# Expert rows sent once and handed from the lower to the higher expert, with the output written by the second pass

## The chip, the cores and the metric

The kernel runs on one core of one Trainium2 chip. The metric is the device time of one execution in microseconds (us), lower is better; several runs are taken and their median is given. The engines are TensorE (PE), VectorE (DVE), ScalarE (ACT), GpSimd (POOL) and SyncE (SP). SP, ACT and POOL also issue DMA transfers, each from a queue of its own.

## What is computed

The input `x` is 2 x 2048 tokens of 128 channels, in float32. First comes a linear attention with a residual, then a mixture of experts with a residual: 8 experts of hidden size 256, two chosen for each of the 4096 tokens, and one shared expert that every token passes.

```python
x = x + _layernorm(attn(_layernorm(x), ...))        # per batch: A = 128x128 matrix, out = xn @ A + bias
# expert layer, on xt = _layernorm(x)
logits = xt @ gate_w.T
_, idx = top_k(logits + beta, 2)
probs = sigmoid(take_along_axis(logits, idx))       # one weight for each of the two experts
eo = (silu(xt @ gate_proj_w[e]) * (xt @ up_proj_w[e])) @ down_proj_w[e]
combined = sum over the two chosen experts of probs * eo
shared_out = (silu(xt @ shared_gate_w) * (xt @ shared_up_w)) @ shared_down_w
x = x + _layernorm(combined + shared_out)
```

## The kernel before

All work is on tiles of 128 tokens. Four tiles are a step (`G = 4`), and there are 8 steps. The program of each engine is written out by hand with semaphores, so that each engine works strictly in its own order.

**Routing stage.** After the attention's matrices are built, a loop over the 8 steps does, for step i: TensorE computes the attention output of step i + 2 (`attention`), transposes the normalised rows (`rows_T`), multiplies them with the router weights (`logits`), counts places with a matmul over the mask of chosen experts (`prefix`), and computes the shared expert of step i - 1 (`shared`) and its down product of step i - 3 (`shared_down`, into `yshT`). VectorE forms the residual `x1` (L804) and its statistics, normalises it into `src` (`normalise`, L823), picks two experts (`choose`, starting with `lgb`, L834), and works out for each token and each of its two experts a row number in the DRAM array `expert_rows` (`places`). GpSimd computes the inverse square roots (`powers`, L508) and issues the scatters (`scatter`, L516), eight a step: each writes 128 rows of 132 floats (the normalised token, where its result goes, and its weight). So every token is written twice, once for each of its experts. ScalarE does squares for the attention's layernorm (L591), copies (`xT_copy`, L598), `second_rows` (L607), tanh, silu, and centres the down weights.

**Tables.** Each expert has a region of `expert_rows`. Its rows are cut into slots of 128, rounded up, so at most 71 slots are needed (`SLOTS`), some of which are empty. VectorE makes a table of the first row and the expert of each slot. The first 12 slots are planned after five of the eight steps (`EARLY = 5`), so that they can be loaded before routing is over; the sync queue loads the others when all rows have been scattered and the ends of the regions are padded (L411).

**Expert slots.** For each slot: the sync queue loads its 128 rows into `rowt` (L392); TensorE transposes them (`row_T`, L1254); ScalarE copies the transpose to `xTr` (L682). ScalarE copies the gate half and VectorE the up half of the slot's expert weights to `wcur` (L692, L1012), three slots ahead. TensorE does gate and up (L1275), ScalarE the silu (L699), VectorE the product (L1026), TensorE the down product (L1290), one slot later, VectorE scales it with the token's weight into `eo` (L1038), and GpSimd scatters it to `expert_results` (L535), where each token has a row for its first and one for its second expert.

**End stage.** When all results have landed, the sync queue and the scalar queue read both arrays back (L425, L722), 8 transfers each. TensorE adds them and the shared part in PSUM (L1312, L1322, L1326), ScalarE squares, GpSimd or VectorE form the factor, VectorE computes the output (L1074), and the sync queue writes it (L428).

## Time and profile before

| | us |
|---|---|
| median of 3 runs | 261.87 |
| lowest, highest | 259.3, 269.81 |
| the profiled execution, its own time | 260.25 |
| its span, first to last instruction | 258.3 |
| mean granted TensorE clock | 0.938 |
| busy: TensorE, VectorE, ScalarE, GpSimd | 225.7, 160.7, 133.0, 170.3 |

The rows quoted below are of that profiled execution. L12 is line 12 of the kernel. "x8" is a count of instructions. "idle before" is how long the engine stood still ahead of a group, and "<-" names what ended that wait; "issue" is time in which it waited for nothing that the profile shows. A matmul of float32 appears as two instructions. The granted clock is 1.00 when TensorE runs at full speed. GB/s counts what the core's DMA engines moved.

### The profile page before, as it was taken

Reading aid. Unit: us, or ns where it says so; the run is one execution under the profiler, and the core shown is the slowest. Engines: PE = TensorE matmul, PEld = TensorE weight load, DVE = VectorE, ACT = ScalarE, POOL = GpSimd, SP = SyncE. Lnnn points to the kernel's source line nnn. Section 1 sums busy time; section 2 is a strip of 40 time slices with the busy share of each in tenths; the row PEclk is TensorE's granted clock in tenths of the full one; section 3 lists DMA queues with packets and bytes.
Section 4 is the critical chain, followed back from the end, with each engine's and each line's share of the span. In section 5 each row is a group of like instructions: output and inputs, shape, how many; then the busy total and the mean of one; then the engine's idle time right before and its main releaser. Section 6 shows DMA issues by size and latency. Waiting matters only on the chain.

```text
span 258.3 us, 5941 instructions
## 1 busy us (share of the span) xinstructions
PE 225.7 (87%) x1466; PEld 177.6 (69%) x1466; DVE 160.7 (62%) x729; ACT 133.0 (52%) x495; POOL 170.3 (66%) x216
## 2 busy tenths in 40 slices
PE   8879775969987959995899999999999999989980
PEld 3758563445443515441899999999999999979340
DVE  4874986647493957587356566665656666631595
ACT  2955691455554432554265565655556565511771
POOL 7963757886878787877465765776766667670630
PEclk9995997799999895999799999999999999999996
DMA  6797001110111111363113333332333333116973
GB/s 172 205 347 188 0 21 54 42 55 31 52 44 42 55 42 52 94 154 111 44 53 95 94 87 91 91 95 76 96 93 80 88 88 96 46 29 203 397 255 123
DMA packets 28316, 26.34 MB, mean 102 GB/s; under 512 B 7015, under 2 KB 22260, under 8 KB 28289
## 3 DMA queue, kind: packets, MB, share of 16 engines
q1 hardware_dynamic: 22448, 15.38, 21.8%
q0 software_dynamic: 4320, 8.53, 10.2%
q10 hardware_dynamic: 1520, 2.10, 2.2%
q8 instruction: 13, 0.21, 0.3%
q14 instruction: 15, 0.11, 0.1%
HBM read 14.77 MB, written 11.68 MB: 102 GB/s over the span
## 4 chain that ended last, share of the span: by engine, by line
PE 54%; POOL 14%; DVE 12%; issue 10%; DMA 5%; ACT 3%; DVEq 1%; POOLq 0%; ACTq 0%
PE bank L1275 21%; PE bank L1290 10%; POOL expert_rows L516 7%; PE bank L1206 6%; POOL rstd L508 3%; PE bank L1103 3%; POOL expert_results L535 3%; PE bank L1179 3%; PE bank L1254 2%; DMA xnT<-expert_results 2%; PE bank L1218 2%; DVE X L1074 2%; PE bank L1140 2%; PE bank L1115 1%; DMA X<-n_L_attn_in_sequence_bwc 1%
## 5 line engine op out<-in xcount | busy, mean ns | idle before, releaser
L535 POOL DMA_INDIRECT expert_results<-eo,rowt x71 | 69.6, 981 | 36.3 <-issue 24.5
L1275 PE MATMUL bank<-xTr,wcur 128*128 128x128 f32 x568 | 76.7, 279 | 4.4 <-DVE wcur L1012 4.4
L516 POOL DMA_INDIRECT expert_rows<-src,slot x64 | 62.5, 976 | 21.8 <-issue 17.1
L1275 PEld LDWEIGHTS bank<-xTr,wcur 128*128 128x128 f32 x568 | 70.7, 196 | 5.2 <-issue 5.2
L1026 DVE TENSOR_TENSOR work<-work,bank 128x256 f32<-128x256 f32 x71 | 29.9, 421 | 38.0 <-ACT work L699 35.4
L699 ACT ACTIVATE work<-bank 128x256 f32<-128x256 f32 x71 | 27.1, 382 | 44.9 <-PE bank L1275 44.9
L1290 PE MATMUL bank<-down,work 128*128 x284 | 43.6, 276 | 0.6 <-DVE work L1026 0.6
L1290 PEld LDWEIGHTS bank<-down,work 128*128 128x128 f32 x284 | 37.3, 191 | 1.1 <-issue 1.1
L1206 PE MATMUL bank<-xT,gu_f 128*128 128x512 f32 x64 | 33.4, 654 | 0.0
L692 ACT ACTIVATE wcur<-gu_f 128x256 f32 x71 | 29.5, 418 | 4.0 <-issue 4.0
L1038 DVE TENSOR_SCALAR eo<-bank,rowt 128x128 f32<-128x128 f32 x71 | 24.4, 343 | 0.6 <-PE bank L1290 0.6
L1012 DVE COPY wcur<-gu_f 128x256 f32 x71 | 21.3, 303 | 5.1 <-issue 5.1
L1206 PEld LDWEIGHTS bank<-xT,gu_f 128*128 128x128 f32 x64 | 12.5, 213 | 10.3 <-issue 9.8
L1254 PE MATMUL bank<-ident,rowt 128*128 128x128 f32 x71 | 19.3, 275 | 0.0
L682 ACT ACTIVATE xTr<-bank 128x128 f32<-128x128 f32 x71 | 19.2, 272 | 0.0
L823 DVE TENSOR_SCALAR src<-x,mv,rstd 128x128 f32<-128x128 f32 x32 | 9.6, 364 | 14.7 <-POOL rstd L508 11.3
L508 POOL TENSOR_TENSOR rstd<-vpe,mhalf 128x8 f32<-128x8 f32 (+1 forms) x10 | 14.0, 1405 | 5.7 <-DVE vpe L797 3.4
L613 ACT ACTIVATE silT<-bank 128x512 f32<-128x512 f32 x16 | 9.5, 591 | 11.4 <-PE bank L1206 11.4
L1179 PEld LDWEIGHTS bank<-gwT,xT 128*128 128x128 f32 x64 | 9.0, 213 | 8.0 <-ACT xT L598 7.4
L1172 PE MATMUL bank<-ident,src 128*128 128x128 f32 x32 | 7.8, 326 | 6.6 <-DVE src L823 6.4
L567 ACT ACTIVATE xn_all<-X,shift,rstd 128x128 f32<-128x128 f32 x32 | 12.7, 483 | 0.7 <-POOL shift L474 0.7
L1103 PE MATMUL bank<-xn_all 128*128 128x128 f32 x64 | 12.4, 298 | 0.7 <-ACT xn_all L567 0.7
(181 smaller groups left out, 349.7 us busy)
## 6 DMA issues: line engine op xcount, KB each, us to landing
rowt<-expert_rows SPq DMA_DIRECT2D x71, 66.0 KB, 1.9
X<-n_L_attn_in_sequence_bwc SPq DMA_DIRECT2D x8, 256.0 KB, 3.8
X<-expert_results SPq DMA_DIRECT2D x8, 256.0 KB, 6.6
xnT<-expert_results ACTq DMA_DIRECT2D x8, 256.0 KB, 7.4
out<-X SPq DMA_DIRECT2D x7, 256.0 KB, 2.7
expert_results<-eo,rowt POOLq DMA_INDIRECT x71, 2.3
gu_f<-in_L_ffn_gate_proj_w SPq DMA_DIRECT2D x1, 1024.0 KB, 7.3
gu_f<-in_L_ffn_up_proj_w SPq DMA_DIRECT2D x1, 1024.0 KB, 9.9
```

The costliest lines, as they stand in the source:

```text
L508: ins = nc.gpsimd.tensor_tensor(rstd[u][:, lo:hi, :], vpe[u][:, lo:hi, :], mhalf[:, lo:hi, :], ALU.pow)
L516: nc.gpsimd.indirect_dma_start(rows_d, bass.IndirectOffsetOnAxis(ap=slot[i % SRC][:, n // TOPK, n % TOPK:n % TOPK + 1], axis=0), src[i % S ...
L535: nc.gpsimd.indirect_dma_start(res_d, bass.IndirectOffsetOnAxis(ap=rowt[v][:, P:P + 1].bitcast(U32), axis=0), eo[v][:], None, bounds_check ...
L692: nc.scalar.activation(wcur[v % COPIES][:, 0:M], gu_f[:, bass.ds(e, 1), 0:M].rearrange("p a m -> p (a m)"), ACT.Copy).then_inc(gate_cur, 1)
L699: nc.scalar.activation(sgate[v % 2], gu_ps[v % 3][:, 0:M], ACT.Silu).then_inc(slot_silu, 1)
L1012: nc.vector.tensor_copy(wcur[v % COPIES][:, M:2 * M], gu_f[:, bass.ds(e, 1), M:2 * M].rearrange("p a m -> p (a m)")).then_inc(up_cur, 1)
L1026: nc.vector.tensor_tensor(hid[v % 4], sgate[v % 2], gu_ps[v % 3][:, M:2 * M], ALU.mult).then_inc(slot_hid, 1)
L1038: nc.vector.tensor_scalar(eo[w][:], y_ps[w % 2], rowt[w][:, P + 1:P + 2], None, ALU.mult).then_inc(eo_done, 1)
L1206: last = mm(ps[:, :], gu_f[:, E, at:at + P], xT[i % 2][:], start=True, stop=True)
L1254: nc.tensor.transpose(rowT_ps[v % 2][:, 0:P], rowt[v][:, 0:P], ident[:]).then_inc(rowT_tr, 1)
L1275: last = mm(gu_ps[v % 3][:, n * P:(n + 1) * P], wcur[v % COPIES][:, n * P:(n + 1) * P], xTr[v % 4][:], start=True, stop=True)
L1290: last = mm(y_ps[w % 2], hid[w % 4][:, a * P:(a + 1) * P], down[:, e, a, :], start=a == 0, stop=a == MC - 1)
```

## The change

1. **A token is sent once.** The two chosen experts of a token are sorted by number. A row now has 388 floats: the normalised token `XN`, a partial sum `PS`, the residual `X1`, two weights `W0` and `W1`, the row of the second pass `DEST` and the token's number `ID`. It is scattered to the region of its lower expert, four scatters a step instead of eight.
2. **Two passes.** There are 16 regions, 8 for the lower and 8 for the higher expert. The first pass has 38 slots, the second 38, 76 in all. A slot of the first pass adds its weighted result to `PS` in the row, and GpSimd scatters the whole row of 388 floats to `DEST`. A slot of the second pass adds its result, ScalarE squares the sum, VectorE forms the factor for six slots at a time with ten linked operations (`factors`, `BATCH = 6`) and computes the output (`result`), and GpSimd scatters 128 floats a row straight to the output. The whole end stage is gone.
3. **The shared result travels in `PS`.** `shared_down` now gives rows rather than their transpose, for all 8 steps, ahead of the first slot; the scatter of step i waits for it and stands three steps later in GpSimd's order, those of the last three steps behind the loop.
4. **Normalising** the residual moves from VectorE (`normalise`) to ScalarE (`row_norm`, four activations a step); `second_rows` goes. `row_norm(i)` is in front of the silus and squares of its iteration, in step 0 in front of `squares(2)`. GpSimd computes a negated mean and a shift for it.
5. **The slots' pipeline** is deeper: 24 row buffers (16 of them are the `src` of the first steps), 6 weight copies made four slots ahead, one PSUM bank for each of 8 slots, the down product three slots behind. Gate halves are copied by ScalarE, up halves by VectorE, as before. VectorE and ScalarE have their slots written out instead of a loop.
6. **Waits of the second pass.** A table `need_i` says how many slots of the first pass must have landed before each load; GpSimd counts the landed ones (`first_landed`), three stores behind, and the sync queue reads the number and waits. The table's twelve parts (`second_part`) run on VectorE in the first 12 slots.
7. 14 padding writes, of 128 rows of 388 floats, instead of 8 of 132.

```diff
-    ROW = P + 4
-    EMPTY_REGION = E * REGION
+    XN, PS, X1 = 0, P, 2 * P
+    W0, W1, DEST, ID = 3 * P, 3 * P + 1, 3 * P + 2, 3 * P + 3
+    ROW = 3 * P + 4
+    ALL_ROWS = 2 * E * REGION
     UNROLL = 12
-    SLOTS = (TOPK * T + E * (P - 1)) // P
-    TURNS = -(-SLOTS // UNROLL)
+    FIRST = (T + (E - 1) * (P - 1)) // P
+    SECOND = FIRST
+    SLOTS = FIRST + SECOND
...
+            for e in (*range(E - 1), *range(E + 1, 2 * E)):
+                row = sp.snap(pad_at[e], min_val=0, max_val=ALL_ROWS)
                 sp.dma_start(rows_d[bass.ds(row, P), :], empty_row[:]).then_inc(pads_out, 16)
...
+            for u in range(STEPS):
+                sp.wait_ge(rows_out[u], SENT)
+            sp.wait_ge(empty_out, 32)
+            sp.wait_ge(pads_out, 16 * 2 * (E - 1))
+            for r in range(UNROLL, SLOTS):
+                if r % UNROLL == 0:
+                    if (r // UNROLL + 1) * UNROLL > FIRST:
+                        sp.wait_ge(second_tables, 1)
+                    sp.reg_load(first_row[0:length(r // UNROLL)], row_i[0:1, group(r // UNROLL)])
+                if r >= FIRST:
+                    b = r - FIRST
+                    sp.wait_ge(first_landed, sp.value_load(need_i[0:1, b:b + 1], min_val=UNROLL, max_val=FIRST))
+                load(r)
...
             def scatter(i):
-                for n in range(G * TOPK):
+                gp.wait_ge(src_done, i + 1)
+                gp.wait_ge(ysh_done, i + 1)
+                for n in range(G):
                     nc.gpsimd.indirect_dma_start(
+                        rows_d, bass.IndirectOffsetOnAxis(ap=slot[i][:, n:n + 1], axis=0),
+                        src[i][:, n, :], None).then_inc(rows_out[i], 16)
...
+                if i >= 3:
+                    scatter(i - 3)
+            for i in range(STEPS - 3, STEPS):
                 scatter(i)
...
+            def landed(r):
+                gp.wait_ge(store_out[ring(r)], 16 * (r // RING + 1))
+                gp.sem_inc(first_landed, 1)
+
+            for r in range(FIRST):
+                gp.wait_ge(first_done, r + 1)
+                nc.gpsimd.indirect_dma_start(
+                    rows_d, bass.IndirectOffsetOnAxis(ap=rowt[ring(r)][:, DEST:DEST + 1].bitcast(U32), axis=0),
+                    rowt[ring(r)][:, :], None, bounds_check=ALL_ROWS - 1, oob_is_err=False
+                ).then_inc(store_out[ring(r)], 16)
+                if r >= 3:
+                    landed(r - 3)
+            for r in range(FIRST - 3, FIRST):
+                landed(r)
+            for r in range(FIRST, SLOTS):
+                gp.wait_ge(out_done, r - FIRST + 1)
+                nc.gpsimd.indirect_dma_start(
+                    out_rows, bass.IndirectOffsetOnAxis(ap=rowt[ring(r)][:, ID:ID + 1].bitcast(U32), axis=0),
+                    rowt[ring(r)][:, PS:PS + P], None, bounds_check=T - 1, oob_is_err=False
+                ).then_inc(store_out[ring(r)], 16)
...
+            def row_norm(i):
+                act.wait_ge(rstd3_done, i + 1)
+                for n in range(G):
+                    nc.scalar.activation(src[i][:, n, XN:XN + P], src[i][:, n, X1:X1 + P], ACT.Identity,
+                                         bias=shift3[i % 2][:, n:n + 1], scale=rstd[i % 2][:, 0, n:n + 1]).then_inc(xt_done, 1)
...
             squares(1)
             normalise(5, 0, G)
+            row_norm(0)
             squares(2)
             xT_copy(0)
-            second_rows(0)
             tanh(0)
...
             for i in range(1, STEPS):
+                row_norm(i)
                 if i >= 2:
                     for a in range(MC):
                         silu(i - 2, a)
...
+            def first_sum(r):
+                row = rowt[ring(r)]
+                nc.vector.scalar_tensor_tensor(out=row[:, PS:PS + P], in0=slot_ps[r % 8][:, 0:C], scalar=row[:, W0:W0 + 1],
+                                               in1=row[:, PS:PS + P], op0=ALU.mult, op1=ALU.add).then_inc(first_done, 1)
...
+            def result(b):
+                if b % BATCH == 0:
+                    factors(b, min(b + BATCH, SECOND))
+                row = rowt[ring(FIRST + b)]
+                nc.vector.scalar_tensor_tensor(out=row[:, PS:PS + P], in0=row[:, PS:PS + P], scalar=rstd4[:, b:b + 1],
+                                               in1=row[:, X1:X1 + P], op0=ALU.mult, op1=ALU.add).then_inc(out_done, 1)
...
+                lag = BEHIND + BATCH + 1
+                if r - lag >= FIRST and r < SLOTS + BEHIND + 1:
+                    result(r - lag - FIRST)
+            for r in range(SLOTS + BEHIND + 1):
+                routed(r)
+            for b in range(SLOTS + BEHIND + 1 - (BEHIND + BATCH + 1) - FIRST, SECOND):
+                result(b)
...
             pe.wait_ge(x1_done, STEPS * G)
             pe.wait_ge(place_c, STEPS * 3)
-            pe.wait_ge(early_tables, 1)
+            shared_down(STEPS - 3)
+            shared_down(STEPS - 2)
+            shared_down(STEPS - 1)
+            pe.wait_ge(down_c, 2 * (E + 1))
             load_experts(0)
-            row_T(0, 0)
-            row_T(0, 1)
-
-            shared_down(DIRECT - 1)
-            pe.wait_ge(down_c, 2 * (E + 1))
-            pe.wait_ge(hid_done, STEPS * MC)
-            for r in range(SLOTS + 1):
+            for r in range(BEHIND):
+                row_T(r)
+            for r in range(SLOTS + BEHIND):
                 routed(r)
```

## Rows read from the trace of the kernel before

**Rows 1.** Stretches: us, busy (count) by engine, granted clock, DMA share, GB/s.

```profile
57.00:105.00 48.00, 40.97 (x153) 21.15 (x154) 33.14 (x193) 21.01 (x73) 37.90 (x37) 0.89 0.14 46
...
128.00:226.90 98.90, 98.90 (x885) 98.50 (x884) 61.07 (x203) 57.73 (x203) 65.72 (x67) 1.00 0.32 83
226.90:258.30 31.40, 22.42 (x126) 15.80 (x124) 15.84 (x61) 12.21 (x72) 10.31 (x14) 0.93 0.58 206
```

**Rows 2.** Waits of VectorE, 128 to 226 us: total us, times, longest.

```profile
DVE work L1026 <- ACT work L699: 31.8, 59, 1.2
...
DVE work L1026 <- PE bank L1290: 2.7, 4, 0.8
```

**Rows 3.** Groups by line: count, busy us, mean ns, idle before, releasers.

```profile
L1275 PE MATMUL bank<-xTr,wcur 128*128 128x128 f32 x568 | 76.7, 279 | 4.4 <-DVE wcur L1012 4.4
...
L535 POOL DMA_INDIRECT expert_results<-eo,rowt x71 | 69.6, 981 | 36.3 <-issue 24.5 <-DVE eo L1038 11.8
L516 POOL DMA_INDIRECT expert_rows<-src,slot x64 | 62.5, 976 | 21.8 <-issue 17.1 <-DVE slot L868 4.3 <-DVE vpe L797 0.3
...
L567 ACT ACTIVATE xn_all<-X,shift,rstd 128x128 f32<-128x128 f32 x32 | 12.7, 483 | 0.7 <-POOL shift L474 0.7
```

**Rows 4.** Timeline of one routing step: start us, us, engine, line, idle before.

```profile
92.90 1.67 POOL L508 TENSOR_TENSOR rstd<-vpe,mhalf 128x8 f32<-128x8 f32 x1
94.61 1.28 DVE L823 TENSOR_SCALAR src<-x,mv,rstd 128x128 f32<-128x128 f32 x4 [2.99 <-POOL rstd L508]
```

**Rows 5.** Timeline at the last slot.

```profile
226.91 1.06 PE L1275 MATMUL bank<-xTr,wcur 128*128 128x128 f32 x8
```

**Rows 6.** Chain that ended last: start us, us, what.

```profile
37.03 1.14 ACT work L591 x8
...
109.26 1.82 PE bank L1218 x4
111.40 6.13 PE bank L1206 x14
...
231.15 2.38 DMA expert_results<-eo,rowt
```

**Rows 7.** Timeline: xT of steps 0, 1; lgb of steps 2, 3, 7.

```profile
28.66 0.60 ACT L598 ACTIVATE xT<-bank 128x512 f32<-128x512 f32 x1 [0.21 <-PE bank L1172]
...
38.05 0.61 ACT L598 ACTIVATE xT<-bank 128x512 f32<-128x512 f32 x1
...
55.18 0.19 DVE L834 TENSOR_TENSOR lgb<-bank,beta_bc 128x32 f32<-128x32 f32 x1 [1.43 <-PE bank L1179]
...
64.29 0.19 DVE L834 TENSOR_TENSOR lgb<-bank,beta_bc 128x32 f32<-128x32 f32 x1 [1.32 <-PE bank L1179]
...
109.29 0.19 DVE L834 TENSOR_TENSOR lgb<-bank,beta_bc 128x32 f32<-128x32 f32 x1 [1.74 <-PE bank L1179]
```

**Rows 8.** Timeline: early loads on the sync queue, first matmuls of slot 0.

```profile
106.16 6.13 SPq L392 DMA_DIRECT2D rowt<-expert_rows  x12
...
123.81 1.93 PE L1275 MATMUL bank<-xTr,wcur 128*128 128x128 f32 x8 [4.36 <-DVE wcur L1012]
```

**Rows 9.** DMA: GB/s of 40 slices; issues with KB each and us to landing.

```profile
GB/s 172 205 347 188 0 21 54 42 55 31 52 44 42 55 42 52 94 154 111 44 53 95 94 87 91 91 95 76 96 93 80 88 88 96 46 29 203 397 255 123
...
rowt<-expert_rows SPq DMA_DIRECT2D x71, 66.0 KB, 1.9
X<-n_L_attn_in_sequence_bwc SPq DMA_DIRECT2D x8, 256.0 KB, 3.8
...
expert_results<-eo,rowt POOLq DMA_INDIRECT x71, 2.3
```

**Rows 10.** Timeline of VectorE in the end stage.

```profile
252.06 1.13 DVE L1074 SCALAR_TENSOR_TENSOR X<-bank,rstd,x 128x128 f32<-128x128 f32 x4
...
254.54 0.16 DVE L1061 RECIPROCAL guess<-root 128x2 f32<-128x2 f32 x1
254.73 0.16 DVE L1063 TENSOR_TENSOR guess<-guess 128x2 f32<-128x2 f32 x1
```

More of the change, by code:

```diff
@@ L337, in after, with ring, group, length @@
                 eng.wait_ge(s, value)
-        def slots(body, lag, eng):
-            for v in range(UNROLL):
-                body(0, v)
-            with eng.Fori(1, TURNS - 1) as j:
-                for v in range(UNROLL):
-                    body(j, v)
-            for r in range((TURNS - 1) * UNROLL, SLOTS + lag):
-                body(r // UNROLL, r % UNROLL)
-        def uses(v):
-            return len(range(v, SLOTS, UNROLL))
-        def unit_at(j, v):
-            return j + v // UNROLL, v % UNROLL
+        def ring(r):
+            return r % RING
+        def uses(v):
+            return len(range(v, SLOTS, RING))
+        def group(j):
+            return slice(j * UNROLL, min((j + 1) * UNROLL, SLOTS))
+        def length(j):
+            return min(UNROLL, SLOTS - j * UNROLL)
+        def wait_tables(eng, j):
+            if j == 0:
+                eng.wait_ge(early_tables, 1)
+            else:
+                eng.wait_ge(expert_table, 1)
+            if (j + 1) * UNROLL > FIRST:
+                eng.wait_ge(second_tables, 1)
         def tiles(t, s):
@@ L394, in loads, with load @@
-            def loads(j, n):
-                sp.reg_load(first_row[0:n], row_i[0:1, bass.ds(j * UNROLL, n)])
-                for v in range(n):
-                    load(j, v)
-            sp.wait_ge(early_tables, 1)
-            for u in range(SRC):
-                sp.wait_ge(rows_out[u], SENT * len(range(u, EARLY, SRC)))
-            loads(0, UNROLL)
-            pad_at = [sp.alloc_register(f"pad_at{e}") for e in range(E)]
+            def load(r):
+                after(sp, store_out[ring(r)], r // RING * 16)
+                row = sp.snap(first_row[r % UNROLL], min_val=0, max_val=ALL_ROWS)
+                sp.dma_start(rowt[ring(r)][:, :], rows_d[bass.ds(row, P), :]).then_inc(row_in[ring(r)], 16)
@@ L431, in _ @@
+            for v in range(RING):
+                sp.wait_ge(store_out[v], 16 * uses(v))
         @block.gpsimd
@@ L964, in _ @@
             xnT_copy(4)
-            normalise(0)
             residual(1)
@@ L1215, in shared_down @@
                 pe.wait_ge(xT_sb, min(i + 4, STEPS))
-                after(pe, ysh_done, i)
-                for a in range(MC):
-                    last = mm(ysh_ps[:, :], down[:, E, a, :], hT[i][a], start=a == 0, stop=a == MC - 1)
+                if i != STEPS - 2:
+                    after(pe, ysh_done, i)
+                for n in range(G):
+                    for a in range(MC):
+                        last = mm(ysh_ps[i][:, n * P:(n + 1) * P], hT[i][a][:, n * P:(n + 1) * P], down[:, E, a, :],
+                                  start=a == 0, stop=a == MC - 1)
                 last.then_inc(ysh_mm, 1)
```

581 lines of the change are left out of this document (260 added, 321 removed).

## Prediction

> **What bounds the kernel now.** I read the table by stretch first. The kernel has three stages: routing until about 105 us, the expert slots from 124 to 230 us, and an end stage. Among the slots TensorE is busy for all of 98.9 us, at a granted clock of 1.00, that is at 2.4 GHz [rows 1]. The 885 matmuls of that stretch are 13 a slot (8 of L1275, 1 of L1254, 4 of L1290), so 68.1 slots pass in 98.9 us: 1.453 us a slot, and TensorE alone sets it. Every other engine has room there: VectorE waits 31.8 + 2.7 us in those 68 slots, 0.51 us in each [rows 2].
>
> Then the timeline of the routing stage. From the third step on GpSimd sets the pace. The eight scatters of one step are each about 0.98 us with some 0.30 us ahead (17.1 us over 58 of them) [rows 3]; with a power of 1.67 us a step takes it 11.8 us. VectorE then sits 2.99 us idle until that power is there [rows 4]. TensorE is busy for 41 of 48 us and is granted only 0.89 there [rows 1].
>
> Last the chain that ended last. The final slot's first matmul starts at 226.91 [rows 5], the last result has landed at 231.15 + 2.38 = 233.5 us [rows 6], and only then are both result arrays read back, added, normalised and written, until 258.3. From that matmul to the end it is 31.4 us [rows 1], none of it beside slots.
>
> **The change, part by part.** All times are set against this profiled execution: span 258.3 us, time 260.25, so 1.95 us lie around the span. The median of the runs shown is 261.87, 1.6 us above it; 2% either way is about what a measurement of this kernel can tell from no change.
>
> *More slots.* Each pass needs (4096 + 7 x 127) / 128 = 38 slots, so 76 in place of 71. Matmuls a slot stay 13. Five slots more: 5 x 1.453 = **+7.3 us**.
>
> *Routing.* GpSimd now issues 4 scatters a step: 4 x 1.27 + 1.67 + two small operations of 0.2 = 7.2 us, so it stops being the pace. What comes next is TensorE with ScalarE. In the interval between the third and fourth lgb, before the scatters had pushed anything back, a step took 64.29 - 55.18 = 9.1 us [rows 7]; the mean over the five intervals from there is (109.29 - 55.18) / 5 = 10.8. But the normalising moves from VectorE to ScalarE: four activations of about 0.40 us (12.7 us for 32 of L567 [rows 3]), 1.6 us a step. Later most of it falls into ScalarE's waits for matmuls. I take 9.5 us a step, so the five steps give back 5 x (10.8 - 9.5) = 6.5 us.
> It is not hidden at the front. In step 0 the new activations, and behind them the squares of attention step 2 (1.14 us), stand ahead of the copy of xT at 28.66 (before, the squares ran before the normalised rows were there); that is +1.8 us. In step 1 ScalarE was busy right up to its squares at 37.03, so the copy of 38.05 comes later by 1.8 + 1.6 = 3.4 us [rows 6, 7]. From there to the third lgb the work is serial on TensorE (batch 1's chain, shared gate and up of step 0), so it passes through, 3.6 us with a link more. Routing ends 6.5 - 3.6 = 2.9 us earlier, the last lgb at 106.4.
> Behind routing all eight shared results must be in the rows before they are scattered. Two more shared down products, 1.82 us each [rows 6], stand ahead of slot 0, and the last needs the copy of the one before. After the last lgb: 8.2 us to the end of the shared gate and up (111.40 + 6.13 - 109.29) [rows 6, 7], 3 x 1.82 and 0.7 us for that copy, 14.4 us; then on ScalarE 0.7 us of copy, some 0.8 us of register load, four weight copies in 1.3 and a row's copy. 106.4 + 17.6 = 124.0 against 123.81 now: **+0.2 us**. So what GpSimd gives is spent before slot 0. Two slots at half clock, as now (1.93 us for the first eight matmuls against 1.06 for those of the last slot [rows 5, 8]), I leave in.
>
> *Rows of 1552 bytes in place of 528.* No row here shows such a scatter. Bounds for GpSimd's part: below, the same 0.98 us, since the rows of 528 bytes (L516) and 512 bytes (L535) cost 976 and 981 ns [rows 3]; above, by bytes, 0.98 x 2.94 = 2.9 us. I take the lower, because equal counts of rows cost equally. Landing: 2.3 us now for 66 KB; 256 KB of X take 3.8 [rows 9], so 3 to 4 for 199 KB.
> The Trainium skill (DMA: Bandwidth & Descriptors, "Anatomy of one DMA — SWDGE (gpsimd) path") gives a transfer about 2.0 us plus bytes at 436 GB/s; by it 199 KB would land in 2.5 us, and the sum would be the same. The trace's 1.9 and 2.3 us for 66 KB stand on either side of its 2.15.
>
> *The wait for slot 12.* Slots 0 to 11 need scatters of steps 0 to 4 only. Step 4's now waits for its shared result (about 109), so the early loads start at 116.6 instead of 106.16 [rows 8]; row 0 is there by 119.5, ahead of its need. Loads from 12 on wait for everything: scatters of steps 5 to 7, which GpSimd ends at about 132.4 and which land at 135, and 14 padding writes of that width (8 narrow ones now). Bytes between 116.6 and then: (12 + 12 + 14) x 199 KB = 7.6 MB. The highest slice of the page moved 397 GB/s, the densest of the inputs 347 [rows 9]; at 370 GB/s 20.5 us, until 137. Load 12 lands at 140, and TensorE, in order, comes to that row's transpose at 139.4, with all later matmuls queued behind it: **+1.0 us** (0 to 8). Were there no 12 early slots as cover, it would be 16.
>
> *Among the slots.* TensorE needs the same. ScalarE gets a square and its accumulator read (0.3 us) in the second pass, within its waits. VectorE works 1.453 - 0.51 = 0.94 us a slot. In the first pass it gets twelve small table parts, 4.7 us over 12 slots, against 6.1 us of room: nothing. In the second it gets one more multiply-add (0.28, four in 1.13) and a sixth of ten linked operations at 0.20 (0.33) [rows 10]: 1.55 us, 0.10 over the slot's time, for 28 slots. The lag of 2.8 us stays within the three slots that TensorE runs ahead, so it costs no slot, but the end comes later: **+2.5 us** (0 to 4). The second pass's loads wait until the rows of lower experts have landed. With the router's choices for these inputs the tightest is slot 48, which needs 30 stored slots, 14 slots ahead of its load's use; that hides it, and the sync queue's extra register load too.
>
> *The end.* The read-back, adds and last layernorm are gone. From the last slot's first matmul: hidden after 1.9 us; VectorE's last four turns 2.1; ten links 2.0; one result 0.35; GpSimd starts store 30 at 6.5. Eight stores remain, seven pitches of 1.30 = 9.1, and the last lands 2.4 later: 18.0, with 0.1 to the end 18.1, against 31.4 now: **-13.3 us**. GpSimd has caught up by then: its last scatter of the first pass and its first of the second are ten slots apart.
>
> Sum: +7.3 + 0.2 + 1.0 + 2.5 - 13.3 = **-2.3 us**; span 256.0, time 256.0 + 1.95 = **258.0 us**, 0.9% below the profiled 260.25.
>
> **The rivals.**
> *More of it hidden: 253.5.* If the detour at the front of routing is absorbed (GpSimd's long pauses between 46 and 105 gone, TensorE holds 2.4 GHz where it now has 0.89), or VectorE keeps up and slot 12 does not wait, 3.4 or 3.5 us less: 254.5; both, 251. For it: TensorE's matmuls cost half as much at full clock. Against it: the order of ScalarE's work is fixed.
> *GpSimd becomes the bound by the wide rows: 271.* Place: the 38 stores of the first pass. They start at 132.4, and the load of slot 48 needs 30 of them landed, with 5 us for two transfers, at 190.7: up to 1.78 us a store costs nothing. At 2.2 us it costs 30 x 0.42 = 12.6 us. It would have to be more than 0.4 us dearer than the 1.27 + 0.1 that I take; the two equal prices of 512 and 528 bytes speak against it.
> *The transfers choke before slot 12: 265.* If the rows move as among the slots now (the loads and scatters there keep the engines 0.32 busy at 83 GB/s [rows 1], 260 GB/s at full), 7.6 MB take 29 us: the load lands at 148.5 and costs 9 in place of 1 us, minus what VectorE's lag then gets back: 265. Against it: wider rows ran at 347 to 397.
> *GpSimd and VectorE block each other: 263.* In the second pass a result has both inputs in on-chip memory. If each holds GpSimd's store back for its 0.35 us, a store takes 1.30 + 0.35, 0.2 over the slot time, 28 times: 5.5 us at the end. The scatters beside the copies L1012 now show no such time: all 71 average 981 ns [rows 3].
> The Trainium skill (SBUF — State Buffer, "SBUF: two separate sides") says that VectorE with two SBUF inputs and GpSimd hold a shared port pair exclusively; that is this rival.
>
> **How the numbers follow.** Forecast 0.38, own range 255 to 261; more hidden 0.31; GpSimd by width 0.14; choke 0.12; blocking 0.05. The range 251 to 268 leaves out the far case of wide rows and little else. Faster by over 2% is below 255: 0.8 of the rival of that sign and a quarter of the forecast's spread, 0.35. Slower: 0.14 + 0.12 and part of blocking, 0.27. Within 2%: 0.38.
>
> **What would show it.** Steps of about 9.5 us between lgb operations and the last near 106; slot 0 near 124; 76 slots at 1.45; row 12's transpose with at most a few us of wait; GpSimd's 0.98 us for the wide rows; 18 to 21 us from the last slot's first matmul to the end. The prediction is wrong if wide stores cost GpSimd over 1.8 us, if TensorE pauses in the first pass after slot 12, or if routing ends by 103 us.

## The result, and the profile after

| | before | after |
|---|---|---|
| median, us | 261.83 (258.77 to 269.81, 10 runs) | 277.13 (275.24 to 279.31, 10 runs) |
| profiled execution: time, span, us | 260.25, 258.3 | 276.2, 274.5 |
| mean granted clock | 0.938 | 0.88 |

The ratio is 1.062, with a 95% interval of 1.056 to 1.068: slower, where 258.0 and a range of 251 to 268 had been forecast. Some executions of either kernel ran some per cent longer at a lower clock; every ratio here leaves them out and the medians may hold them, so small differences are read from the ratios. The prediction's own marks say where to look: the last lgb, the first matmuls of the first and the last slot, the end.

| mark, us of the profiled execution | forecast | measured |
|---|---|---|
| last lgb | 106.4 | 105.8 |
| slot 0, first eight matmuls | 124.0 | 123.93 |
| from there to the last slot's first matmul | 111.4 | 122.4 |
| from there to the last store's landing | 20.5 | 20.2 |
| from there to the end of the span | 0.1 | 8.0 |

The second row is the same mark as in before, 123.81 [rows 8]; the third was 103.1 there (226.91 - 123.81 [rows 5, 8]), to which five slots add 7.3 and the wait for slot 12 a forecast 1.0. So two stretches hold the whole miss of 18.5 us: 11.0 among the slots and 7.9 behind the last store.

Stretches of after, with the columns of [rows 1]: us, busy (count) by engine, granted clock, DMA share, GB/s.

```profile
57.00:105.00 48.00, 42.87 (x236) 27.13 (x234) 33.38 (x205) 30.52 (x108) 24.76 (x29) 1.00 0.16 59
123.20:149.00 25.80, 15.61 (x120) 15.42 (x120) 10.74 (x36) 9.67 (x35) 12.99 (x14) 0.77 0.91 308
149.00:203.00 54.00, 54.00 (x479) 54.00 (x478) 34.14 (x114) 31.93 (x116) 31.68 (x32) 0.98 0.83 254
...
245.00:274.50 29.50, 4.46 (x38) 4.08 (x36) 10.76 (x50) 3.48 (x17) 14.66 (x15) 0.64 0.09 29
```

The first pass from 149 on is as forecast, TensorE busy for all of it. The second line is not: 10 of 26 us idle beside DMA engines at 0.91. The timeline of TensorE there:

```profile
136.55 0.27 PE L1291 MATMUL bank<-ident,src 128*128 128x128 f32 x1
136.66 0.61 PE L1322 MATMUL bank<-down,work 128*128 x4
137.11 1.06 PE L1310 MATMUL bank<-xTr,wcur 128*128 128x128 f32 x8
147.63 0.47 PE L1291 MATMUL bank<-ident,src 128*128 128x128 f32 x1 [9.46 <-DMA src<-expert_rows]
147.89 1.13 PE L1322 MATMUL bank<-down,work 128*128 x4
148.82 1.92 PE L1310 MATMUL bank<-xTr,wcur 128*128 128x128 f32 x8
```

The transpose of row 12 waits 9.46 us for its load, and the matmuls behind it run at half clock (1.92 in place of 1.06). The sync queue in the same time, from the timeline, and what it waits for between 100 and 150 us:

```profile
116.88 4.15 SPq L391 DMA_DIRECT2D rowt<-expert_rows  x8
121.22 2.93 SPq L391 DMA_DIRECT2D src<-expert_rows  x4
125.85 11.99 SPq L406 DMA_DIRECT2D expert_rows<-empty_row  x14
145.13 5.10 SPq L391 DMA_DIRECT2D src<-expert_rows  x10
```

```profile
SPq L395 <- DMA expert_rows<-src,slot: 15.7, 2, 8.7
SPq L412 <- DMA expert_rows<-empty_row: 5.9, 1, 5.9
```

The 14 padding writes go out from 125.85 to 137.84, the last lands at 144.1, and load 12 is issued at 145.13. Stretches of 4 us there:

```profile
116.00:120.00 4.00, 3.22 (x29) 3.06 (x29) 2.56 (x10) 1.19 (x2) 1.92 (x2) 1.00 0.52 125
...
124.00:128.00 4.00, 4.00 (x24) 4.00 (x25) 0.92 (x4) 1.56 (x8) 3.08 (x4) 0.65 1.05 396
...
136.00:140.00 4.00, 2.17 (x20) 1.97 (x18) 2.46 (x9) 1.40 (x5) 1.27 (x2) 1.00 1.08 358
140.00:144.00 4.00, 0.00 (x0) 0.00 (x0) 0.44 (x2) 0.00 (x0) 1.97 (x2) 0.56 0.67 242
```

In the second pass the pitch of the slots is 1.45 us but for the places where VectorE runs the factors. VectorE and TensorE at one of them, two timelines:

```profile
206.88 0.34 DVE L1070 SCALAR_TENSOR_TENSOR src<-bank,src 128x128 f32<-128x128 f32 x1
207.14 0.16 DVE L1052 TENSOR_SCALAR vpe<-sumsq 128x6 f32<-128x6 f32 x1
...
208.95 0.17 DVE L1061 SCALAR_TENSOR_TENSOR rstd<-ratio,rstd 128x6 f32<-128x6 f32 x1
209.15 0.35 DVE L1077 SCALAR_TENSOR_TENSOR src<-src,rstd 128x128 f32<-128x128 f32 x1
209.42 0.42 DVE L1084 TENSOR_TENSOR work<-work,bank 128x256 f32<-128x256 f32 x1
...
210.47 0.41 DVE L1084 TENSOR_TENSOR work<-work,bank 128x256 f32<-128x256 f32 x1
```

```profile
209.18 1.06 PE L1310 MATMUL bank<-xTr,wcur 128*128 128x128 f32 x8
210.45 0.30 PE L1291 MATMUL bank<-ident,rowt 128*128 128x128 f32 x1 [0.21 <-DVE src L1070]
...
211.20 1.06 PE L1310 MATMUL bank<-xTr,wcur 128*128 128x128 f32 x8
```

Ten linked operations hold VectorE for 2.0 us, the slot takes 2.02, and there are four such places, 2.6 us over 1.45 a slot in all. Behind the lump VectorE catches up: its turn for a slot (product, copy, sum, result) is 1.05 us, from 209.42 to 210.47. In before it had 0.51 us a slot to spare and no such lump [rows 2].

The wide rows cost GpSimd nothing. Groups by line, beside 976 and 981 ns in [rows 3]:

```profile
L513 POOL DMA_INDIRECT expert_rows<-src,slot x32 | 31.4, 982 | 23.2 <-ACT src L619 15.5 <-issue 6.7 <-ACT src L609 0.9
L546 POOL DMA_INDIRECT out<-src x26 | 26.1, 1002 | 24.6 <-DVE src L1077 20.9 <-issue 3.1 <-DVE rowt L1077 0.6
L536 POOL DMA_INDIRECT expert_rows<-src x22 | 21.8, 992 | 10.3 <-issue 4.5 <-DVE src L1065 3.4 <-DMA expert_rows<-src 1.6
```

Last the end of the chain that ended last, and of GpSimd's timeline:

```profile
257.54 1.35 POOLq L67
259.20 0.98 POOL out L546
...
264.35 0.98 POOL out L546
```

GpSimd's last store ends at 265.34 and lands at 266.5. The span goes on to 274.47. What fills it is in neither view: in the trace's own records engines have a DRAIN at the end of the program, and the span ends 0.2 us behind the last of them, before and after. After, the sync engine's ends at 266.87, GpSimd's at 274.24, 8.90 us behind its last store. Before, GpSimd's ended 7.86 us behind its last instruction too, at 256.07, and the sync engine's at 258.05: it was covered by the output's writes.

### The profile page after: what moved, and what is told of

Same layout as the page of the kernel before. It is cut to its first block, busy times and chain, and to the rows that moved or that the text cites. A ratio compares the mean times of both kernels' runs of the same rounds, so it can differ in the third digit from the quotient of the medians.

```text
span 274.5 us, 6160 instructions
## 1 busy us (share of the span) xinstructions
PE 220.4 (80%) x1527; PEld 186.5 (68%) x1527; DVE 169.0 (62%) x795; ACT 145.5 (53%) x541; POOL 142.6 (52%) x197
## 4 chain that ended last, share of the span: by engine, by line
PE 49%; DVE 13%; SPq 9%; ACT 9%; issue 7%; DMA 6%; POOL 4%; POOLq 1%; DVEq 0%
PE bank L1310 18%; PE bank L1322 9%; PE bank L1234 5%; PE bank L1207 3%; SPq L406 3%; ACT work L592 3%; DMA expert_rows<-empty_row 3%; PE bank L1291 3%; PE bank L1168 2%; PE bank L1248 2%; ACT src L609 2%; SPq L391 2%; POOL out L546 2%; PE bank L1131 2%; PE bank L1143 2%
## 5 line engine op out<-in xcount | busy, mean ns | idle before, releaser
L1310 PE MATMUL bank<-xTr,wcur 128*128 128x128 f32 x608 | 82.5, 280 | 0.7 <-ACT xTr L684 0.7
L1310 PEld LDWEIGHTS bank<-xTr,wcur 128*128 128x128 f32 x608 | 76.2, 197 | 0.9 <-ACT xTr L684 0.9
L513 POOL DMA_INDIRECT expert_rows<-src,slot x32 | 31.4, 982 | 23.2 <-ACT src L619 15.5
L546 POOL DMA_INDIRECT out<-src x26 | 26.1, 1002 | 24.6 <-DVE src L1077 20.9
L696 ACT ACTIVATE wcur<-gu_f 128x256 f32 x76 | 31.4, 417 | 5.4 <-issue 5.2
L536 POOL DMA_INDIRECT expert_rows<-src x22 | 21.8, 992 | 10.3 <-issue 4.5
L684 ACT ACTIVATE xTr<-bank 128x128 f32<-128x128 f32 x76 | 20.5, 272 | 8.9 <-PE bank L1291 8.9
L536 POOL DMA_INDIRECT expert_rows<-rowt x16 | 15.8, 987 | 17.2 <-DVE rowt L1065 11.0
L1291 PE MATMUL bank<-ident,src 128*128 128x128 f32 x48 | 13.4, 280 | 9.9 <-DMA src<-expert_rows 9.5
L546 POOL DMA_INDIRECT out<-rowt x12 | 11.9, 994 | 5.2 <-DVE rowt L1077 3.1
L1291 PEld LDWEIGHTS bank<-ident,src 128*128 128x128 f32 x48 | 7.0, 146 | 10.4 <-DMA src<-expert_rows 9.7
L609 ACT ACTIVATE src<-src,shift,rstd 128x128 f32<-128x128 f32 x32 | 13.1, 479 | 1.1 <-POOL shift L505 1.1
```

The lines of the kernel that those rows point to most:

```text
L513: nc.gpsimd.indirect_dma_start(rows_d, bass.IndirectOffsetOnAxis(ap=slot[i][:, n:n + 1], axis=0), src[i][:, n, :], None).then_inc(rows_out ...
L536: nc.gpsimd.indirect_dma_start(rows_d, bass.IndirectOffsetOnAxis(ap=rowt[ring(r)][:, DEST:DEST + 1].bitcast(U32), axis=0), rowt[ring(r)][: ...
L546: nc.gpsimd.indirect_dma_start(out_rows, bass.IndirectOffsetOnAxis(ap=rowt[ring(r)][:, ID:ID + 1].bitcast(U32), axis=0), rowt[ring(r)][:, ...
L684: nc.scalar.activation(xTr[r % 6][:], slot_ps[r % 8][:, 0:P], ACT.Copy).then_inc(xTr_done, 1)
L696: nc.scalar.activation(wcur[r % COPIES][:, at:at + M], gu_f[:, bass.ds(e, 1), at:at + M].rearrange("p a m -> p (a m)"), ACT.Copy).then_inc ...
L1291: nc.tensor.transpose(slot_ps[r % 8][:, 0:P], rowt[ring(r)][:, XN:XN + P], ident[:]).then_inc(rowT_tr, 1)
```

## The experiments

Theory: (a) the padding writes' backlog before slot 12 is 10 us of the miss; (b) VectorE's factors are 2 to 3 us; (c) GpSimd's drain is 7.4 us, from the end of the sync engine's to the end of its own; the detour at the front of routing is a fourth candidate. Medians are compared with after's 277.1 and with the kernel before, run beside each.

**All padding first.**

```diff
+            pad_at = [sp.alloc_register(f"pad_at{e}") for e in range(TOPK * E)]
+            sp.wait_ge(pad_ready, 1)
+            sp.reg_load(pad_at, pad_row[0:1, 0:TOPK * E])
+            for e in (*range(E - 1), *range(E + 1, 2 * E)):
+                row = sp.snap(pad_at[e], min_val=0, max_val=ALL_ROWS)
+                sp.dma_start(rows_d[bass.ds(row, P), :], empty_row[:]).then_inc(pads_out, 16)
             sp.wait_ge(early_tables, 1)
             for u in range(EARLY):
                 sp.wait_ge(rows_out[u], SENT)
```

> The 14 padding writes go ahead of the early loads on the sync queue, into the time (109 to 116 us) in which that queue now waits for the scatters of step 4; nothing else changes. Theory (the padding writes stand in the way of load 12, by their 2.8 MB and by their place in the queue): load 12 then waits only for the scatters of steps 5 to 7, which GpSimd ends at 132.4, so it is issued near 135.5 and TensorE's 9.46 us at 147.6 shrink to 1 us or less, and no slot runs at half clock there: 8.5 to 10.5 us less, 267 to 269 against 277. Rival (the transfers choke as a whole, whoever is first: the early loads and late scatters now compete with the rest of the padding): load 12 lands near 143, 4 to 5 us less, 272.

270.7 us (1.038 of before, 1.031 to 1.046). No wait at slot 12 at all, but the 14 writes hold the early loads back, and TensorE waits for row 0 instead:

```profile
111.69 8.63 SPq L398 DMA_DIRECT2D expert_rows<-empty_row  x14
123.19 4.34 SPq L391 DMA_DIRECT2D rowt<-expert_rows  x8
```

```profile
PE bank L1291 <- DMA rowt<-expert_rows: 6.9, 2, 6.2
```

Slot 0 comes at 128.78, 4.85 us later: the stall at slot 12 with the half-clock matmuls behind it was 11.2 us, less that is 6.3, and 6.4 was measured. The place is right, the move only half a cure.

**Six first, eight behind.** The same block cut in two.

> Six of the 14 padding writes go ahead of the early loads on the sync queue, eight stay behind them. In the run with all 14 ahead the wait at slot 12 was gone but slot 0 came 4.9 us later. Theory (the sync queue stands idle from 110 to 115.7, which is room for six): slot 0 at 124 to 125 as in the changed kernel, and load 12 limited by the scatters of steps 5 to 7, issued near 136, so the wait at slot 12 is 0 to 2 us instead of 9.5: 8 to 10 us under 277, 267 to 269. Rival (eight padding writes of 194 KB beside twelve loads and twelve scatters still fill the DMA engines): a wait of 4 us or more at slot 12, 271 to 273.

275.9 us (1.054; 1.048 to 1.061), worse than both theories had it. Slot 0 comes 2.8 us later than in after (routing alone ended 2.3 later in this execution), TensorE still waits 7.0 us for row 12, as the rival had it, and now the sync queue waits for the scatters, not the padding:

```profile
SPq L418 <- DMA expert_rows<-src,slot: 9.7, 2, 6.8
```

GpSimd issued the last scatter at 133.7, and it landed at 142.5, 8.8 us later, where the median one of after takes 2.8 us. So the order of the sync queue alone does not explain it. The reading that is left, and that the next run tests: any 194 KB write in this stretch lengthens the backlog in front of what load 12 needs.

**Seven ahead, seven out of the stretch.** The padding of the first half's regions goes ahead of the early loads, that of the second half's is issued among the first pass's loads. `pad(e)` is one padding write.

```diff
+            for e in range(E - 1):
+                pad(e)
...
-            sp.wait_ge(pads_out, 16 * 2 * (E - 1))
+            sp.wait_ge(pads_out, 16 * (E - 1))
...
+                if FIRST - 8 <= r < FIRST - 1:
+                    pad(E + 1 + r - (FIRST - 8))
+                if r == FIRST:
+                    sp.wait_ge(pads_out, 16 * 2 * (E - 1))
```

> Only the seven padding writes of the first half's regions are ahead of slot 12 (issued before the early loads); the seven of the second half are issued among the first pass's loads 30 to 36, and only loads from 38 on wait for them. Theory (a backlog in the DMA engines: between 124 and 140 us they move 347 to 396 GB/s, so each 199 KB write in that stretch delays the last scatter's landing and load 12 by 0.5 us; seven taken out altogether and seven moved ahead leave 28 transfers, 5.6 MB, behind 117 us, 15 us): the scatters of step 7 land near 136, the wait at slot 12 is 0 to 1.5 us in place of 9.5, slot 0 at most 1 us later: 267 to 269 against 277. Rival (the software DMAs land late because GpSimd's queue is served slowly, whatever the padding): still 4 us or more at slot 12, 271 or more.

266.98 us (1.027; 1.022 to 1.032): 10.1 us less than after, 9.2 by the two ratios. Slot 0 is at 123.00, and of the 9.46 us this is left:

```profile
138.51 0.33 PE L1299 MATMUL bank<-ident,src 128*128 128x128 f32 x1 [0.72 <-DMA src<-expert_rows]
```

(a) is shown, and with the size it was given.

**Fewer linked operations.** The first run, on the kernel after, was meant to have five of the ten in `factors`. Its edit takes eight of them out, both refinements of the inverse root, so two are left and the output's last layernorm is only rough; it serves for the time alone. The second, on top of the run with six padding writes first, has eight and computes the factor in full. Its edit:

```diff
-                link(nc.vector.tensor_tensor(t, t, v, ALU.mult))
-                link(nc.vector.tensor_scalar(q, t, 0.375, -1.25, ALU.mult, ALU.add))
-                link(nc.vector.tensor_tensor(q, q, t, ALU.mult))
-                link(nc.vector.scalar_tensor_tensor(out=y, in0=q, scalar=1.875, in1=y, op0=ALU.add, op1=ALU.mult))
+                link(nc.vector.scalar_tensor_tensor(out=t, in0=t, scalar=-0.5, in1=v, op0=ALU.mult, op1=ALU.mult))
+                link(nc.vector.scalar_tensor_tensor(out=y, in0=t, scalar=1.5, in1=y, op0=ALU.add, op1=ALU.mult))
```

> VectorE's ten linked operations per six results are cut to five: the second refinement of the inverse root is left out, so the last layernorm's scale is only good to some 1e-3. Theory (VectorE is over the slot's time in the second pass, so each of its six groups costs half a slot and the last two lie open at the end): 5 x 0.2 us less per group, six groups and the tail: 1.5 to 4 us less, 273 to 275.5. Rival (the pause of TensorE in each group comes from elsewhere, register loads or ScalarE): within 0.5 us of 277.

> The same, and the second refinement in the factors as a plain Newton step: eight linked operations in place of ten, with the same result to some 1e-6. VectorE theory (0.2 us for each linked operation, six groups in the slots, two after them): 1.5 to 2.5 us less than the run with only the padding split, 265 to 267; if VectorE is not the bound, the same time as that run.

Two: 273.0 us (1.043; 1.033 to 1.054), 4.1 less, and not one slot of the second pass is over 1.45 (208.74, 210.19, 211.63 where after has 209.18, 211.20). From the last slot to the end it is 26.6 in place of 28.1: eight operations at 0.20 us are 1.6. Eight: 274.4 (1.050) against 275.9 (1.054), 1.5 less. (b) is shown.

**GpSimd late in the kernel before.**

```diff
+            gp.wait_ge(sum_done, UNITS)
+            nc.gpsimd.memset(mhalf[:, 0, 0:1], -0.5)
```

> The kernel before, with one more GpSimd instruction at its end: a memset of one column that waits for the last sum of VectorE (about 3 us ahead of the end). Theory (GpSimd's drain at the end of the program lasts 7.5 to 9 us from GpSimd's last instruction, whatever that is; before it lay beside the output's writes): the drain now starts near 255.5 and ends near 263.5, span and time 5 to 6 us longer, 267. Rival (the drain waits for software DMAs, long done here): no change, 261.9.

267.0 us (1.023; 1.016 to 1.030). One memset of 0.1 us costs 2.3%, 6 us; the profiled span is 6.2 longer. The memset is GpSimd's last line in the timeline, and the span is 264.5:

```profile
256.32 0.10 POOL L550 MEMSET mhalf<- 128x1 f32 x1 [7.78 <-DVE X L1076]
```

Its drain ends at 264.26, 7.84 behind. So the drain alone explains an exposed end, and not this change's stores.

**What the drain's length goes by.** Small programs with n indirect DMAs of 128 rows of 512 bytes, one execution of each.

> A small program of its own, which computes nothing of the reference: zeros are written to the output by the sync queue, VectorE then spends some 20 us on memsets, and GpSimd ends with one memset. No software DMA. It measures GpSimd's drain at the end. If the drain is a fixed price of having used software DMAs, it takes 0.2 us here (as the drain at the start of the program, 0.17); if it is a fixed price of any program's end, 7.8 us as in the kernel before with a late memset.

> The same small program with one indirect DMA of 128 rows on GpSimd, 20 us or so ahead of GpSimd's last memset and long landed. If a software DMA anywhere makes the end dear: 7.8 us from the memset to the end of the drain. If the price grows with their number (71 and 64 in the kernel before): well under 1 us.

> The small program (none of the reference's work) with 16 indirect DMAs of 128 rows, one at a time, each waited for, then a memset on GpSimd. With 0 and 1 such DMAs GpSimd's last drain took 0.18 and 0.27 us. If the drain grows with the number of software DMAs issued (7.6 us after 108 or 135 of them): 0.9 to 1.6 us. If it is the same for any number over a few: 7.6 us. If it depends on how they are waited for or on what else the program does: under 0.3 us.

> The same with 108 indirect DMAs, as many as the changed kernel issues. Growth with their number: 7 to 8 us between the last GpSimd instruction and the end of its drain, as in the changed kernel. If it is under 1 us, the drain's length comes from something else than the number of software DMAs.

> The small program (none of the reference's work) with 135 indirect DMAs, as many as the kernel before issues, whose last drain ended only 7.85 us behind its last GpSimd instruction, where the line through the small programs gives 0.2 + 135 x 0.082 = 11.2. If the line holds for any number: 11.2 us. If there is a ceiling (the drain's work is on at most some 90 to 110 entries): 7.9 to 9.1 us.

```
n                    0     1     16     108    135
last drain, us     0.18  0.27   1.50   9.03   2.00
```

Neither "a fixed price of software DMAs" nor "a fixed price of the end" holds: 0.18 us and 0.082 us for each. The last value breaks the line, and the timeline of that run shows why. Before its 114th DMA, GpSimd pauses once:

```profile
290.39 0.96 POOL L68 DMA_INDIRECT out<-Z,row  x1 [1.53 <-DMA out<-Z,row]
294.46 0.97 POOL L68 DMA_INDIRECT out<-Z,row  x1 [3.11 <-issue]
```

Steps are 2.5 us, this one 4.07. Behind the pause come 22 more, and 0.18 + 22 x 0.082 = 1.98, as if something were cleared there and the count began anew. But the kernel before, with 135 too, pauses at its 114th as well. The result that this scatter waits for is done at 200.56, and it starts 1.8 us later, where 0.8 us is usual when GpSimd is free:

```profile
200.22 0.34 DVE L1038 TENSOR_SCALAR eo<-bank,rowt 128x128 f32<-128x128 f32 x1
202.38 0.98 POOL L535 DMA_INDIRECT expert_results<-eo,rowt  x1 [1.43 <-DVE eo L1038]
```

Its drain is 7.86 us all the same, which fits neither the line (11.2) nor a count from the pause (2.0). With the late memset it is the same, the pause and 7.84. What the pause does, and what the drain counts beyond it, stays open.

**A drain where GpSimd is idle.** One instruction between its first-pass and second-pass stores, in the kernel after.

```diff
             for r in range(FIRST - 3, FIRST):
                 landed(r)
+            nc.gpsimd.drain()
```

> The changed kernel with one more GpSimd instruction, a drain, between its last store of the first pass and its first of the second, where GpSimd stands idle for 12.8 us (196.5 to 210.3). Theory (a drain costs 0.2 us and 0.08 us for each software DMA issued since the one before it: 0.18, 0.27, 1.50, 9.03 us after 0, 1, 16, 108 in the small programs): the drain in the middle takes 5 to 6 us after 70 software DMAs, hidden, and the last one 3.3 us after the remaining 38 in place of 8.9: 5.6 us less, 271.5 against 277.1. Rival (the price at the end counts all of the program's software DMAs, whatever was drained in between): no change, 277.

272.8 us (1.045; 1.039 to 1.052), 4.3 us less than after. In the records the middle drain takes 5.79 us after 70 software DMAs, beside the 12.9 us in which GpSimd waits anyway, and the last one ends 3.16 us behind the last store, after 38 (the line gives 5.9 and 3.3). The profiled span, 271.5, is only 2.9 us under after's although 5.7 are gone at the end: slot 12's wait and VectorE are as before, and routing came 1.4 us later in this execution (slot 0 at 125.34). (c) is shown: what is drained earlier is not drained at the end.

**The front of routing.** Steps 0 and 1 normalised on VectorE again, `row_norm(i)` on ScalarE only from i = 2.

> The rows of steps 0 and 1 are normalised on VectorE again, those of steps 2 to 7 stay on ScalarE. Theory (the detour at the front is the four activations and what stands ahead of them in ScalarE's order): the third lgb comes at 56 to 57 in place of 61.8, the last at 101 in place of 105.8, the end 4 to 5 us earlier, 272 to 273. Rival (the lower granted clock up to 57 us, 0.73 against 0.88, is what costs, and not the order): the lgb come 1 us earlier at most, 276. Third possibility: routing ends 5 us earlier but slot 12 waits for the same padding writes, which all follow the last count, so all of it still passes on.

276.8 us (1.058; 1.046 to 1.070), nothing gained. The third lgb is at 60.75 (61.78 in after, 58.83 and 60.35 in the runs with padding first and with short factors, which have the same front as after). Of the two expectations the rival's is met (1 us, 276). What differs from before is the clock too. From 28 to 57 us, before, then after, then this run, then the run with all padding first:

```profile
28.00:57.00 29.00, 21.06 (x117) 14.56 (x117) 19.42 (x118) 16.92 (x67) 20.75 (x23) 0.88 0.11 35
```

```profile
28.00:57.00 29.00, 23.04 (x103) 17.60 (x102) 15.89 (x96) 16.61 (x63) 6.84 (x12) 0.65 0.00 0
```

```profile
28.00:57.00 29.00, 23.52 (x105) 17.62 (x105) 18.07 (x104) 14.34 (x56) 6.77 (x11) 0.65 0.00 0
```

```profile
28.00:57.00 29.00, 21.77 (x108) 14.35 (x108) 15.62 (x96) 17.00 (x70) 5.44 (x9) 0.82 0.00 0
```

The copy of xT of step 0 comes at 30.54 with the activations gone and at 30.68 with them: ScalarE's squares in front of it then wait for matmuls at half clock. The last line puts a size to the clock: the same front as after's, granted 0.82 in place of 0.65, has its third lgb 3.65 us behind before's (58.83 against 55.18) in place of 6.6. So some 3 us of the 6.6 go with the clock; that the rest is the order's, which was forecast at 3.6, is not shown, since leaving the activations out moved 1.0. Nor does an earlier third lgb bring an earlier end of routing: in the run with all padding first TensorE was granted 0.50 from 62 to 66 us, the next step took 12.3 us in place of 9.4, and the last lgb came at 105.77, as in after. In the nine other runs with this front it lies between 105.2 and 108.8, a spread that hides a gain of 1 us.

**All that helped together.** Seven and seven padding writes, eight linked operations, a group's six results in four turns of VectorE instead of six; without and with the middle drain.

> The same with eight linked operations in the factors in place of ten, and the six results of a group issued in four turns (1, 2, 2, 1) in place of six. This is the best version in sight. Expected from the parts: 1.5 to 2.5 us for the eight linked operations and about 1 us for the earlier results at the end, 264 to 266.5, still 1 to 2% over the kernel before at 261.8, since five more slots (7.3 us) and GpSimd's drain at the end (7.4 us) remain. If it comes under 262, one of those two is not what it seems.

> All that helped together: seven padding writes ahead of the early loads and seven among the first pass's loads, eight linked operations, the results of a group in four turns, and the drain between the passes. From 266.2 (the same without the drain) less 5.6: 260.5 to 261, level with the kernel before at 261.8 or half a per cent under it. By the rival theory of the drain: 266.

Without the drain 266.25 us (1.018; 1.013 to 1.023), by the ratio 2.4 us under the seven-and-seven run (1.027), where the eight operations alone brought 1.5. What the earlier results brought, nothing or up to 1 us, is not told apart by these runs. With it 260.56 us over 12 runs, against 260.69 of before: 0.996, 0.992 to 1.001, no difference. In its timeline GpSimd's pause that holds the drain, and no wait for row 12 in TensorE's (slots 9, 10 and 11 at 140.64, 142.09 and 143.81):

```profile
191.83 0.98 POOL L544 DMA_INDIRECT expert_rows<-src  x1 [0.31 <-issue]
203.23 1.11 POOL L555 DMA_INDIRECT out<-src  x1 [10.42 <-DVE src L1085]
```

**More drains, among the stores.** Four, ahead of stores 7, 13, 19 and 25 of the second pass, in that version.

> The best version with four more drains on GpSimd, ahead of the 7th, 13th, 19th and 25th store of the second pass, where GpSimd waits 1.3 to 1.8 us for the next group's factors. By the price found (0.2 us and 0.08 us for each software DMA since the last drain: 5.79 us after 70, 3.16 us after 38) each takes 0.7 us, hidden, and the last one 1.3 us after 14 in place of 3.2: 1.8 us less, 258.8 against 260.6, 0.8% under the kernel before. If a drain waits for landings too (2.3 us for each store), each lies open by 1 to 2 us, GpSimd falls behind and the time is 262 to 266.

265.9 us (1.016; 1.008 to 1.023), by the ratio 5 us worse. GpSimd's wait ahead of such a store was 1.40 and is now

```profile
214.31 1.13 POOL L557 DMA_INDIRECT out<-src  x1 [2.95 <-issue]
```

In the records these drains end 2.15, 2.09, 2.35 and 1.59 us behind the store before, where the line gives 0.7 for six. What they wait for is that store's landing: it lands at 213.22, 223.77, 234.46 and 244.34, and each drain ends 0.28 or 0.29 us behind that, which is the price of about one DMA (0.27). So a drain does not end before the last transfer has landed, but the price of those landed earlier is paid meanwhile: after 38 and 108 the flight of the last one, 1.2 us, adds nothing to the line (3.16 and 8.90 us from the last store's end, where it gives 3.3 and 9.0). In a stream in which GpSimd has 0.15 us a slot to spare, each of the four is a loss; in the long pause the drain was free.

## Why the prediction was wrong

*Right.* The bound was TensorE, 1.45 us a slot, before and after. Five more slots cost 7.3. Steps of routing at 9.4 us (9.5 forecast), though in the nine other runs with this front the one behind the third lgb took 11.1 to 12.4. Slot 0 at 123.93 (124.0). GpSimd's price of a wide row, 982 to 1002 ns (0.98 taken, rival at 1.78 and over: false). No wait for slot 48. Of the two transfers' times, the scatters landed in 2.8 us at the median and the stores of the first pass in 4.1 to 4.5 (3 to 4); the Trainium skill's formula (DMA: Bandwidth & Descriptors, "Anatomy of one DMA — SWDGE (gpsimd) path"), 2.5, is near the first and not the second, which ran beside the loads. The rival in which GpSimd and VectorE block each other has nothing for it: results took 345 ns (L1077) and the stores beside them 994 to 1002.

*Right by misses that cancel.* The front of routing lost 6.6 us by the third lgb, not 3.6: half-clock matmuls came on top of the order that was costed. The last two steps took 7.9 us, not 9.5, since there is nothing of a later step left beside them. The sum came out 0.6 us early. And the last store's landing came 20.2 us behind the last slot's first matmul (20.5), but by another path. The forecast had VectorE 2.5 us late by then and eight stores to go from 9.0 us on. VectorE's factors for the group before had ended just then, and GpSimd issued fourteen stores without a wait, at 1.30 us each, from 1.2 us on:

```profile
247.51 0.98 POOL L546 DMA_INDIRECT out<-src  x1 [1.71 <-DVE src L1077]
```

That the two sums agree is luck.

*Wrong, first: "The wait for slot 12", +1.0 us.* It was 10.2, with the half clock behind it 11.2 in place of 1.0. The rate was well chosen (347 to 396 GB/s from 124 to 140 us against 370 taken); the step that failed is the sum of 7.6 MB in 20.5 us, until 137. Four things were missing there. GpSimd stores first-pass rows at 132.7 to 137.6 into the same stretch, four of 199 KB: 2.1 us. The early loads do not start at the full rate (125 GB/s from 116 to 120, 316 from 120 to 124): 2.6 us. At the end it sags to 242: 1.4 us. And the load is issued 1 us after the last padding has landed, behind a register load. 137 + 2.1 + 2.6 + 1.4 = 143.1 against 144.1 for that landing, so 1.0 us is not accounted for, and 145.13 for the issue. The rival "transfers choke before slot 12" had the place and the price (9 us), but by a rate of 260 GB/s that never was. It got 0.12 where a sum with almost no slack (load 12 landing 0.6 us after its need) against 16 us of exposed cost called for more.

*Wrong, second: the lag of VectorE, "so it costs no slot".* The sum of 1.55 us a slot was too high: six turns of 1.05 and one lump of 2.0 are 8.3 us, 1.38 a slot, so there was no excess of 0.10 and no lag that grows. In each full group the first three products behind the factors come 1.7, 1.3 and 0.5 us behind ScalarE's silu, and the fourth 0.03 us behind it, as in slots without factors. But the ten operations come in one piece of 2.0 us, and the slot in which they fall is short of time while the five others are not. The forecast counted on the three slots that TensorE runs ahead, but something nearer holds TensorE: the transpose of slot r goes into the bank of slot r - 8 and waits until VectorE has read that slot's sum out of it (L1070, the wait in the timeline above; four in the pass). Cost: 2.6 us at four places. (Against these two misses among the slots, 10.2 and 2.6, the first nine slots took 1.1 us less than before's, 13.2 against 14.3, and some tenths lie elsewhere: 11.0.) An average over six slots hides a lump that the buffer does not.

*Wrong, third: "with 0.1 to the end".* 8.0 us. The profile of before could have shown it only in its records, where GpSimd's drain ends 7.86 us behind its last instruction. I took the end of the program to be the last transfer's landing, for a change that makes GpSimd the last engine to work. All three fell on the same side, and the forecast gain of 2.3 was smaller than each.

*The whole, by the runs.* Against the kernel before: after 1.062, with the padding out of the way 1.027 (9 us), with eight operations and the earlier results 1.018 (2.4), with the drain in the pause 0.996 (5.6; 4.4 in the kernel after). There it is 22.1 us from the last slot's first matmul to the end, where before has 31.4 [rows 1] and after 28.1: 9.3 us off the end, against five more slots and the rest of these costs. The change without its three misses is worth what it costs, and no more.

## What to carry to other kernels

When work moves to the last place of an engine, ask what that engine does after its last instruction: let it finish early, or give it its drain in a pause it has anyway, one long enough for the last transfer to land and the drain to be paid. An operation that comes once in several slots has to fit into the slot in which it falls, whatever the average is. Before a stretch where one load waits for all writes, count every byte in flight there, the next stage's first stores too, and treat a slack smaller than the error of that count as none. Padding that only a later stage reads belongs behind the loads of the earlier one.

## What was not expected of the hardware

- GpSimd's drain grows with the software DMAs since the last drain: 0.18 us after none, 1.50 after 16, 5.79 after 70, 9.03 after 108; but 2.00 after 135 in a small program and 7.86 after 135 in the kernel before. It does not end before the last transfer under way has landed (0.28 us behind that landing, after six).
- Before its 114th software DMA GpSimd stood still for about 1.6 us in the small program (a step of 4.07 in place of 2.50); the kernel before pauses at the same count.
- A scatter of 128 rows of 1552 bytes costs GpSimd the same as one of 512 bytes (982 and 981 ns).
- Behind a backlog, 199 KB land 6.9 us (padding, after) or 8.8 us (scatter, with six padding writes first) after the issue; in after the core moved 347 to 396 GB/s then. A scatter takes 2.8 without one.
